# A graph kernel's first layer: stores of edge counts on another queue, a step's aggregates reported later, two ScalarE functions placed earlier in a block

## What was changed

It has three parts. (1) The store of a block's counts is issued by SyncE; ScalarE raises `count_made` for it. (2) `step_ready` no longer ends a step: it comes in the next step, behind the first group of `agg(0)`. (3) `root` in `agg(1)` and `exp` in `agg(3)` come behind the first of the block's four groups; they came behind the second. Two lists of semaphores become one to make room.

```diff
+FIRST, REST = ALL[:1], ALL[1:]
...
 @block.sync
-            with sp.Fori(0, NS) as s:
+            def counts_out(b, par):
+                take(sp, count_made[par])
+                sp.dma_start(counts[ds(b * B, B), :], flat(count_cur[par])).then_inc(count_stored[par], 16)
+
+            def layer0(s, more):
                 take(sp, rowa_used)
                 sp.dma_start(row_a, rows(rows_a, s)).then_inc(rowa_in, 16)
                 take(sp, aggs_ready)
                 sp.dma_start(agg_s[:, :, 0:D], rows(agg_rows0, s)).then_inc(rowa_in, 16)
+                if more:
+                    counts_out(s * AB + P0 + 1, (P0 + 1) % 2)
                 take(sp, rowx_full)
                 sp.dma_start(rows(rows_x, s), x1).then_inc(rowx_free, 16)
+                for i in range(1, more):
+                    counts_out(s * AB + P0 + i + 1, (P0 + i + 1) % 2)
+
+            with sp.Fori(0, (P0 + 1) // 2) as q:
+                for j in range(2):
+                    counts_out(q * 2 + j, j)
+            with sp.Fori(0, NS - 2) as s:
+                layer0(s, AB)
+            layer0(NS - 2, AB - 1)
+            layer0(NS - 1, 0)
...
 @block.scalar, in keep_adjacency and the functions around it
                     act.sem_inc(count_full[par], 1)
-            def keep_counts(b, par):
-                act.dma_start(counts[ds(b * B, B), :], flat(count_cur[par])).then_inc(count_stored[par], 16)
+                    act.sem_inc(count_made[par], 1)
...
 for b in range(2):
                 keep_adjacency(b, new=True)
-                keep_counts(b, b)
             keep_aggregate(0, agg_rows0)
             with act.Fori(0, P0 // 2) as q:
                 for j in (1, 2):
                     keep_adjacency((j + 1) % 2)
-                    keep_counts(q * 2 + j + 1, (j + 1) % 2)
                     keep_aggregate(q * 2 + j, agg_rows0)
-            step_ready()
             def layer0(s, more, last=False):
...
-                            if groups[-1] == GR - 1:
-                                keep_counts(s * AB + P0 + i + 1, (P0 + i + 1) % 2)
...
-                agg(0)
+                agg(0, FIRST)
+                step_ready()
+                agg(0, REST)
                 copy_turned(4)
-                agg(1, LO)
+                agg(1, FIRST)
                 root(sd[:, :])
-                agg(1, HI)
+                agg(1, REST)
                 copy_turned(2)
                 units(0, J0, lambda j: b1_col[:, j:j + 1], ACT.Gelu)
                 agg(2)
-                agg(3, LO)
+                agg(3, FIRST)
                 exp(lt[:, :, :])
-                agg(3, HI)
-                if more:
-                    step_ready()
+                agg(3, REST)
```

More of the change, by code:

```diff
@@ L273, in program @@
                              "w_c_loaded", "biases_c_loaded", "b1_loaded"))
-        l_x = [sem(f"x_loaded{s}") for s in range(NS)]
         const_full = sem("consts_made")
@@ L289, in program @@
         count_full, count_used, count_stored = pair("counts_full"), pair("counts_used"), pair("counts_stored")
+        count_made = pair("counts_made")
         counts_copied = sem("counts_copied")
@@ L331, in program @@
         msg_full, msg_stored = sem("messages1_full"), sem("messages1_stored")
-        step_got = [sem(f"step_results_gathered{s}") for s in range(NS)]
+        step_got = [sem(f"step_rows_loaded{s}") for s in range(NS)]
         aggs_used = sem("step_aggs_used")
@@ L395, in _ @@
             for i in range(5):
-                sp.dma_start(x_big[:, 5 * i:5 * i + 5, :], xv[:, 5 * i:5 * i + 5, :]).then_inc(l_x[i], 16)
+                sp.dma_start(x_big[:, 5 * i:5 * i + 5, :], xv[:, 5 * i:5 * i + 5, :]).then_inc(step_got[i], 16)
             take(sp, tables_made)
@@ L1434, in _ @@
             for s in range(NS):
-                dve.wait_ge(l_x[s], 16)
+                dve.wait_ge(step_got[s], 16)
                 for i in range(G):
@@ L1873, in nodes1 @@
                 dve.wait_ge(rowx_in, 16)
-                dve.wait_ge(step_got[s], 16)
+                dve.wait_ge(step_got[s], 32)
                 for i in range(G):
```

## The program it belongs to

```python
xn = layernorm(x)
# graph sum: weighted sum over edges into each node
act_neighbor = segment_sum((xn @ W_neighbor)[src] * edge_weight[:, None], dst, num_segments=3125)
x = x + (xn @ W_self + act_neighbor + bias) + linear_attention(xn)
# expert layer: one shared hidden layer, softmax gate, best of 8 experts
H = gelu(layernorm(x) @ W1 + b1)
probs = softmax(H @ Wg + bg)
x = x + probs[best] * (H @ Wd[best] + bd[best])
# the second layer needs out- and in-degrees and an unweighted sum over the same edges
```

## Where the time went without the edit

| | before |
|---|---|
| median time of 3 runs | 3339.53 us |
| profiled execution | 3344.69 us, span 3343.1 us |
| TensorE busy | 2486.1 us (74%) |
| VectorE busy | 1164.6 us (35%) |
| ScalarE busy | 1082.2 us (32%) |
| chain: TensorE / DMA / "another core or an unknown queue" | 57% / 15% / 13% |

### Its profile

How to read it: one execution, slowest core, us unless ns; L and a number is a source line. 1 busy time by engine, 2 the same in 40 slices (tenths; PEclk the granted TensorE clock), 3 DMA queues, 4 the chain that set the end, 5 groups by cost and what they waited for, 6 DMA issues and landing times.

```text
span 3343.1 us, 39111 instructions
## 1 busy us (share of the span) xinstructions
PE 2486.1 (74%) x11905; PEld 1988.6 (59%) x11906; DVE 1164.6 (35%) x2489; ACT 1082.2 (32%) x1985; POOL 585.2 (18%) x482
## 2 busy tenths in 40 slices
PE   0766699978679688795499646588787787844787
PEld 0344588867667567674488534466565566633676
DVE  4433477745352535431100243112332323231111
ACT  3212377755455444451133221001112121111222
POOL 1510001100100100102122100221212121213454
PEclk9877599988788798887699878798887887876999
DMA  3221111110110110104222231321221212033443
GB/s 127 70 70 42 45 38 38 42 56 27 35 46 20 44 38 23 58 26 126 73 75 60 75 129 64 99 63 51 54 58 46 64 41 64 26 96 74 92 82 63
DMA packets 162714, 202.06 MB, mean 60 GB/s; under 512 B 59800, under 2 KB 131119, under 8 KB 162580
## 3 DMA queue, kind: packets, MB, share of 16 engines
q0 software_dynamic: 75168, 89.11, 11.5%
q1 hardware_dynamic: 74062, 82.40, 7.6%
q10 hardware_dynamic: 13350, 28.87, 2.5%
HBM read 108.51 MB, written 93.74 MB: 60 GB/s over the span
## 4 chain that ended last, share of the span: by engine, by line
PE 57%; DMA 15%; another core or an unknown queue 13%; DVE 4%; ACT 4%; SPq 3%; issue 2%; POOL 1%; ACTq 0%; DVEq 0%; POOLq 0%
PE bank L703 53%; DMA agg_rows<-agg_t 8%; PE bank L709 4%; DMA arena<-agg_rows 3%; DMA counts<-count_a 1%; POOL w_adj L553 1%; SPq L475 1%; ACT arena L1221 1%; ACT t L1108 1%; SPq L396 1%; SPq L468 1%; DMA rows_b<-arena 0%; SPq L473 0%; DMA out_rows<-arena,ids_cur 0%
## 5 line engine op out<-in xcount | busy, mean ns | idle before, releaser
L703 PE MATMUL bank<-xg,w_adj 125*125 125x256 f32 (+1 forms) x2500 | 662.8, 404 | 11.1 <-POOLq L71 11.1
L703 PE MATMUL bank<-arena,row_hot 128*125 128x100 f32 x3200 | 447.4, 289 | 120.1 <-remote 70.9
L703 PEld LDWEIGHTS bank<-arena,row_hot 128*125 128x125 f32 x3200 | 442.0, 205 | 156.8 <-issue 135.2
L703 PEld LDWEIGHTS bank<-xg,w_adj 125*125 125x125 f32 x2500 | 462.6, 198 | 77.0 <-issue 12.6
L709 PE MATMUL bank<-ident,arena 125*128 125x125 f32 (+1 forms) x650 | 146.5, 352 | 365.4 <-remote 268.3
L703 PE MATMUL bank<-t,w_h 128*128 128x250 f32 (+1 forms) x1184 | 328.7, 431 | 16.3 <-remote 10.6
L709 PEld LDWEIGHTS bank<-ident,arena 125*128 125x128 f32 (+1 forms) x650 | 89.8, 175 | 419.6 <-issue 415.0
L1146 ACT ACTIVATE w_adj<-bank 125x200 f32<-125x200 f32 x400 | 213.4, 533 | 340.0 <-PE bank L703 329.9
L1513 DVE TENSOR_TENSOR row_hot<-iota_all,arena 128x2000 f32<-128x2000 f32 x100 | 223.9, 2239 | 271.2 <-PE bank L703 268.1
L703 PEld LDWEIGHTS bank<-t,w_h 128*128 128x128 f32 x1184 | 231.9, 201 | 110.2 <-issue 58.5
L703 PE MATMUL bank<-w_adj,arena 128*125 128x256 f32 x1024 | 241.1, 393 | 0.0
(11 more groups left out here) (314 smaller groups left out, 3019.5 us busy)
## 6 DMA issues: line engine op xcount, KB each, us to landing
sorted_in<-pad_rows POOLq DMA_DIRECT2D x16, 878.4 KB, 16.8
arena<-sorted_in SPq DMA_DIRECT2D x49, 251.0 KB
counts<-count_a ACTq DMA_DIRECT2D x13, 781.2 KB
count_a<-counts POOLq DMA_DIRECT2D x13, 781.2 KB, 7.8
counts<-w_qc ACTq DMA_DIRECT2D x12, 781.2 KB
w_qc<-counts POOLq DMA_DIRECT2D x12, 781.2 KB, 6.1
arena<-rows_b SPq DMA_DIRECT2D x5, 1875.0 KB
w_adj<-in_L_ffn_Wd POOLq DMA_DIRECT2D x8, 1024.0 KB, 6.3
```

What stands on the lines that cost most here:

```text
L703: return pe.matmul(o, w, r, start=first, stop=last, skip_group_check=not check)
```

## Measured

New time over old: 0.9745, so faster.

The changed kernel took 3253.49 us (median of 4 runs, 3249.71 to 3254.87) beside 3338.97 us for the kernel before on the same chip: a ratio of 0.9745, 95% interval 0.9723 to 0.9768. The profiled execution took 3254.87 us with a span of 3253.3 us.

A forecast was written before the change was run, and what follows sets the result against it. TensorE was taken to pace the kernel, stopped by three waits per step. Roots 26, exponentials 19.5, late report 30 and count stores 3 us sum to 78.5 us: 3339.5 - 78.5 = 3261 us, range 3246 to 3288.

The forecast's parts named there:

- Root and exponential earlier: TensorE's one-hot waits in `agg(1)` and `agg(3)`: some 6.5 us a time, four roots 26 us, three exponentials 19.5 us.
- The report of the stored sums a step later: Four boundaries, after the nine first blocks and steps 1 to 3: landing off the chain, 7.5 us each, 30 us.
- Count stores off ScalarE: Issue of the count stores taken from ScalarE's queue: worth some 3 us more.
- The way to a slower kernel: SyncE's queue behind count stores at a third of 100 KB/us: 42 us late in four steps, 3429 us; slower 0.03.

## Looking back

### Why the prediction was right, and which term of it was wrong

The forecast was 78.5 us; 85.5 us were measured. The main cause is the one it named: TensorE, which paces this stage, stood still for one-hots because VectorE was waiting for a root and an exponential that ScalarE ran only behind the second group of copies. With these two functions moved, and nothing else, the kernel before went from 3340.5 to 3281.1 us.

- **Root and exponential earlier, forecast 45.5 us.** Right in mechanism, too small in size. Moved alone they gave 59.5 us; with both put back the changed kernel took 3302.3 us, 48.8 us more. By its timeline TensorE's waits fell from 9.14 to 1.82 us at the root and from 10.06 to 2.72 us at the exponential, so 7.3 us each where 6.5 had been taken.
- **What the term left out.** After the shorter wait TensorE is back at its higher clock sooner. The second half of the root's block, the same matmuls, took 16.41 us instead of 17.20 with the granted clock at 0.90 instead of 0.85, a mean between the levels 1.2 and 2.4 GHz; that of the exponential's block 16.29 instead of 17.01. It is 0.7 to 1.0 us a stretch, for which the sum had nothing.
- **The report of the stored sums a step later, forecast 30 us.** Also too small, and not right in its picture. With the report put back at the step's end the changed kernel took 3284.7 us, 31.2 us more; but in the kernel that has the two functions moved and the count stores still on ScalarE's queue, the late report took 3281.1 to 3240.6 us, 40.5 us, or 8.8 to 10.0 us a boundary between steps where 7.5 had been taken. In the changed kernel the landing of the last sum's store (from its issue to its arrival), 8.1 us before, did not go at all four boundaries: at two of them the store now took 10.6 and 11.8 us, and ScalarE still waited about 3.5 us behind the first group. At the other two ScalarE spent 6.1 us of "issue" time, in which the profile shows nothing that it waits for, at the loop's return, which covered the landing.
- **Count stores off ScalarE, forecast a gain of 3 us.** This step failed. With the counts back on ScalarE's queue the kernel took 3240.6 us, 12.9 us less than the 3253.5 us of the change and 8.7 us less than the 3249.3 us of its repeat. The copies did follow a little sooner (28.91 us a block instead of 28.99 in the first blocks), but SyncE now issued the next step's row read, 1250 KB, close behind the count store and ahead of the sum's store that the report waits for (after the nine first blocks 0.91 us behind the one and 0.14 us ahead of the other). With that read put back in the middle of the step and the counts left on SyncE, the kernel took 3241.1 us against 3249.3 us for the change on the same chip, and both waits were gone. The prediction had seen this read move, and looked only at whether it would arrive in time itself.
- **The way to a slower kernel** that it named was SyncE's queue delivering the rows too late for the projections. It did not: at the first three boundaries TensorE's wait ahead of their transposes is 4.33 to 4.36 us in both kernels. The transfers hurt a store beside them instead.

So the nearness of the sum is in part luck. The two gains together were 100.0 us (3340.5 to 3240.6) where 75.5 had been forecast, and the count stores took 9 to 13 us of it back where 3 us more had been forecast. How the DMA engines divide themselves between the queues was not traced. The Trainium skill, "DMA: Bandwidth & Descriptors", section "Queues, rings and completion order", says that each DMA engine takes turns between the queues that have work for it, packet by packet; the later landing beside 2031 KB on another queue agrees with it, and no run here shows the turns themselves.

### What to carry to other kernels

When one engine paces a stage and stops for operands, look for the short function on which their maker waits and see how long ago it was asked for: a 1.5 us detour of the copying engine for an exponential took 7 us off a wait here. When a store is moved to another engine's queue, list what that queue issues behind it and when: a read that had been harmless in the middle of a step cost 8 us beside a store that someone waits for. Let the engine that reports a landing first do work that lasts longer than the landing takes beside other transfers, not only longer than it takes alone: here it took 8.1 us before the change and up to 11.8 us after it.

### What was not expected of the hardware

A 125 KB store behind a 781 KB store on the same queue landed in 8.1 us; with the larger one on another queue and a 1250 KB read behind that, in 10.6 to 11.8 us. A queue of its own did not make it faster.

Where the step loop returns to its head, ScalarE loses several microseconds. In the changed kernel it went on 6.9 us behind the issue of the sum's store there (1061.82 to 1068.68), and 1.4 us behind it after the third step, where straight code follows (1258.42 to 1259.86). The chain calls it "issue", 6.08 and 1.15 us around a table load. In the kernel before, 3.91 us stood behind the landing, so part of the return was hidden in it. What makes it is not shown. The Trainium skill, "Runtime: NRT & Kernel Launch", section "Instruction fetch mechanics", says that a taken branch beyond the fetched pages stalls for a fetch of its target. The rows agree with that in showing the loss only where the loop returns; no run here took the loop away.
